# Layer 1's second Kronecker product: each turn's result added to x by DVE straight from PSUM

## The chip, the cores and the metric

The kernel runs on one core of one Trainium2 chip. The metric is the device time in microseconds (us) of one execution; lower is better. Before the change it took 848.35 us (median of 3 executions, 847.81 to 849.49).

## The reference, cut to what matters

The kernel computes four residual layers over 64 sequences of 32 tokens of 128 features. Each layer is a recurrent or gated part followed by a feed-forward part, and the result is added to `x`. The change lies in layer 1's feed-forward part, a mixture of 64 experts whose matrices are Kronecker products: eight tokens form one row of 32 x 32 values, the router picks two experts per row, and the row is multiplied from both sides.

```python
def kmoe(x_flat, W_router, A, B, scale, bias, d_in1, d_in2, d_out1, d_out2, top_k):
    logits = x_flat @ W_router.T
    vals, idx = jax.lax.top_k(logits, top_k)
    probs = jax.nn.softmax(vals, axis=-1)
    xs = x_flat.reshape(-1, d_in1, d_in2)
    Ag = A[idx]
    Bg = B[idx]
    Y = jnp.einsum('nkoi,nij,nkpj->nkop', Ag, xs, Bg)
    out = jnp.einsum('nkop,nk->nop', Y, probs).reshape(-1, d_out1 * d_out2)
    return out * scale + bias
h = kmoe(x_flat, W_up, A_up, B_up, scale_up, bias_up, D1, D2, F1, F2, TOP_K)
h = jax.nn.gelu(h, approximate=False)
y = kmoe(h, W_down, A_down, B_down, scale_down, bias_down, F1, F2, D1, D2, TOP_K)
...
x = x + _L1_ffn_ref(_L1_cond_ref(x, cond_1024, ...), ...)
x = x + _L2_ffn_ref(_L2_cond_ref(x, ...), ...)
```

`kmoe` runs twice: the first product (up, 32 x 32 to 64 x 64) and the second product (down, 64 x 64 to 32 x 32). The second one's result plus `bias_down` is added to `x`, and layer 2 starts from that `x`.

## The kernel before, in words

`x` stays on the chip as a tile of 128 partitions (features) by 32 tokens by 64 sequences. Each stage is a block: every engine runs its own list of instructions, waits on semaphores inside the block, and all engines meet at a barrier at its end. Layer 1's feed-forward part is this row of blocks: `kron_start`, the first routing (`kron_route`) and gather of expert matrices (`kron_gather`), the first product (`kron_up`), a second routing and gather, and the second product (`kron_down`). After it `gated_scan` starts layer 2: its SyncE (SP) loads weights, its TensorE (PE) multiplies them with `x`, and its DVE, ACT and POOL work on the results.

Both products run in 16 turns, written by the class `Turns`: turns 0 to 3 written out, turns 4 to 15 in a hardware loop of two turns per pass (`Fori`, an even and an odd turn), and then the last steps written out. Inside such a loop the semaphore values to wait for and the addresses depend on the loop counter, so they are computed in registers. `freed` (line 652 when called in a loop) is a wait for a buffer to come free.

A step `s` of `kron_down`, engine by engine:

- POOL copies a turn of the hidden values `H` into `hs` (line 975). After its 16 turns it adds `bias_down` to `x` in four adds of 128 x 512 (line 981).
- ACT copies the gathered matrices of the turn into `ga` and `gb` (lines 1060 and 1063), and then copies the result of turn `s - 3` out of the PSUM tile `pr` into `y` (line 1068). `y` is the SBUF tile `rows`, which the first product has finished with by then.
- PE waits for all it needs (lines 991 to 1000), then issues three groups of matmuls: `pr` of turn `s - 3` (line 1002), `pv` of turn `s` (line 1010) and `py` of turn `s - 1` (line 1021). The wait at line 995 is for `vs` of turn `s - 1`, which `py` needs.
- DVE multiplies `pv` by the router's probabilities into `vs` (line 1032), and masks `py` of turn `s - 1` into `ym` (line 1040), from which PE makes `pr` two steps later.

After the last turn DVE waits for all the copies and for POOL's bias adds, and adds `y` to `x` in four adds of 128 x 512 (line 1053). They are chained by a semaphore. `y` is read with a step of 8 elements, because it holds the eight tokens of a row side by side, while `x` holds the sequences side by side.

In `kron_up` POOL spreads the input rows (line 867), PE works through three groups of matmuls a turn, DVE multiplies twice a turn (line 918 with 512 elements per partition, line 927 with 1024), and ACT copies matrices and applies the activation (lines 942 and 947). POOL is done there after its 16 turns.

## Time and profile before

| What | Value |
|---|---|
| median of 3 executions | 848.35 us (847.81 to 849.49) |
| the profiled execution's own time | 848.24 us |
| its span, first to last instruction | 846.3 us |
| PE busy in the span | 666.9 us, 79% |
| DVE busy | 468.0 us, 55% |
| ACT busy | 371.5 us, 44% |
| POOL busy | 289.2 us, 34% |
| `kron_down`, PE's first matmul to the start of `gated_scan` | 466.8 to 525.3 us of the span |

The profiled execution took 2 us more than its span, for what lies before its first and after its last instruction; it stands 0.1 us below the median. Busy shares are means over many blocks with different limits, so for a change in one block the timeline of that block is what to read: there each row is one instruction or several alike merged, with its start, its length, its engine and line, and, in brackets, how long the engine had been idle and what ended that. PEld is PE's loading of weights, which overlaps PE's matmuls; an engine's name with a q is its sequencer, which runs the register, branch and semaphore instructions.

### The profile page before, as it was taken

What the parts mean: (1) busy time and instruction counts of PE and PEld (TensorE: products, weight loads), DVE (VectorE), ACT (ScalarE), POOL (GpSimd) and SP (SyncE); (2) the same over time, 40 slices, a digit from 0 to 9 for tenths busy, and PEclk for the clock granted to TensorE, in tenths of its full rate; (3) what the DMA queues carried; (4) which work ended last, traced back from release to release, by engine and by line L of the source; (5) the groups of instructions that cost most, each with busy time, mean ns of one, the idle gap of its engine ahead of it and who ended that gap; (6) DMA issues with size and microseconds to landing.
All of it is one profiled execution on the core that took longest, in us unless ns stands there. A gap on an engine that the chain in (4) does not pass through costs nothing. (4 is left out here: it accounts for less than half of the span.)

```text
span 846.3 us, 18560 instructions
## 1 busy us (share of the span) xinstructions
PE 666.9 (79%) x7451; PEld 492.1 (58%) x7451; DVE 468.0 (55%) x935; ACT 371.5 (44%) x702; POOL 289.2 (34%) x407
## 2 busy tenths in 40 slices
PE   4999799999999826499977775904069957899988
PEld 2566577777777625488777653204048746656544
DVE  3566878887866435555418344885023323564664
ACT  2667677877777313523308441441014411132332
POOL 5999528696800000143100444480740051000000
PEclk9999999999999857989998898955569977699999
DMA  6530170321000010020000001703120110313225
GB/s 207 140 120 1 30 207 16 89 62 51 1 1 1 1 31 7 19 87 0 1 2 8 3 0 26 277 0 97 43 79 26 39 47 13 74 29 101 65 61 125
DMA packets 28676, 46.25 MB, mean 55 GB/s; under 512 B 4320, under 2 KB 15584, under 8 KB 27968
## 3 DMA queue, kind: packets, MB, share of 16 engines
q1 hardware_dynamic: 27584, 43.22, 17.7%
q0 software_dynamic: 1024, 2.10, 0.9%
q8 instruction: 46, 0.75, 0.4%
q14 instruction: 22, 0.18, 0.1%
HBM read 40.06 MB, written 5.25 MB: 54 GB/s over the span
## 5 line engine op out<-in xcount | busy, mean ns | idle before, releaser
L541 DVE TENSOR_TENSOR front_hlo<-front_a,front_hhi 128x512 fp32r<-128x512 f32 x144 | 114.1, 795 | 52.8 <-ACT front_hhi L448 51.5
L441 ACT ACTIVATE front_a<-front_up,front_b 128x512 f32<-128x512 f32 x144 | 98.9, 687 | 34.7 <-PE front_up L296 27.2
L448 ACT CAST front_hhi<-front_a 128x512 fp32r<-128x512 f32 x144 | 88.0, 611 | 0.0
L294 PE MATMUL front_y<-front_hhi,front_whi 128*128 128x512 f32 x144 | 59.1, 410 | 8.9 <-DVE front_hlo L541 8.7
L294 PE MATMUL front_up<-front_thi,front_whi 128*128 128x512 f32 x144 | 63.1, 438 | 2.1 <-DVE front_tlo L496 2.1
L295 PE MATMUL front_up<-front_tlo,front_whi 128*128 128x512 f32 x144 | 57.7, 401 | 0.0
L296 PE MATMUL front_up<-front_thi,front_wlo 128*128 128x512 f32 x144 | 57.7, 401 | 0.0
L296 PE MATMUL front_y<-front_hhi,front_wlo 128*128 128x512 f32 x144 | 57.0, 396 | 0.0
L295 PE MATMUL front_y<-front_hlo,front_whi 128*128 128x512 f32 x144 | 56.9, 395 | 0.0
L975 POOL TENSOR_TENSOR down_hs<-kron_H,zero 128x512 f32<-128x512 f32 x16 | 21.1, 1322 | 81.4 <-SPq L62 56.8
L1665 PE MATMUL back_y<-back_hb,sorted_ew 128*128 128x512 f32 x80 | 41.6, 606 | 2.3 <-DVE back_hb L1847 2.3
L294 PEld LDWEIGHTS front_y<-front_hhi,front_whi 128*128 128x128 f32 x144 | 27.0, 188 | 23.2 <-DVE front_hlo L541 17.5
L867 POOL TENSOR_TENSOR tables_space<-kron_rows,kron_cst 128x512 f32<-128x512 f32 x16 | 20.3, 1273 | 58.5 <-PE up_px L884 31.0
L1568 POOL DMA_INDIRECT back_rows<-from_slot,sorted_pos x16 | 15.2, 949 | 61.4 <-DMA from_slot<-sorted_yT 56.8
L947 ACT ACTIVATE kron_H<-up_ph 128x512 f32 (+1 forms) x16 | 17.1, 1068 | 42.9 <-PE up_ph L907 42.9
L1398 PE MATMUL e_glu<-sorted_w,e_hsT 128*128 x92 | 33.5, 492 | 1.0 <-DVE e_hsT L1474 1.0
L1460 ACT ACTIVATE e_a<-e_glu 128x352 f32<-128x352 f32 x23 | 10.7, 463 | 53.3 <-PE e_glu L1398 53.3
L1101 POOL CAST kron_twice<-kron_cst 128x128 bf16<-128x128 f32 x1 | 0.3, 291 | 96.5 <-POOLq L62 96.5
L294 PEld LDWEIGHTS front_up<-front_thi,front_whi 128*128 128x128 f32 x144 | 27.4, 190 | 9.7 <-DVE front_tlo L496 2.2
L907 PE MATMUL up_ph<-tables_space,up_gb 64*64 64x128 f32 x512 | 32.2, 274 | 0.0
L1698 ACT ACTIVATE back_zr<-back_rec 128x128 f32<-128x128 f32 x32 | 8.9, 277 | 51.4 <-PE back_rec L1598 51.4
L296 PEld LDWEIGHTS front_up<-front_thi,front_wlo 128*128 128x128 f32 x144 | 27.5, 191 | 6.7
(320 smaller groups left out, 1626.5 us busy)
## 6 DMA issues: line engine op xcount, KB each, us to landing
front_gate<-gate_rows SPq DMA_DIRECT2D x8, 1024.0 KB, 15.1
back_gate<-gate_rows SPq DMA_DIRECT2D x8, 1024.0 KB, 11.8
front_raw<-in_e_w SPq DMA_DIRECT2D x9, 512.0 KB, 4.4
sorted_w<-in_e_wp SPq DMA_DIRECT2D x8, 544.0 KB, 7.6
front_raw<-in_k_tab SPq DMA_DIRECT2D x4, 1024.0 KB, 4.8
kdn_wdown<-in_k_wdown SPq DMA_DIRECT2D x1, 2048.0 KB, 8.6
by_slot<-sorted_empty SPq DMA_DIRECT2D x1, 1472.0 KB, 14.0
from_slot<-sorted_yT SPq DMA_DIRECT2D x5, 256.0 KB, 2.3
```

Source lines behind the costliest of these rows:

```text
L294: nc.tensor.matmul(out, left[0], right[0], start=start, stop=False)
L295: nc.tensor.matmul(out, left[0], right[1], start=False, stop=False)
L296: return nc.tensor.matmul(out, left[1], right[0], start=False, stop=stop)
L441: nc.scalar.activation(a[:, u % 3, :], up[:, u % 3, :], ACT.Gelu_apprx_tanh, bias=b1[:, u % UNITS:u % UNITS + 1]).then_inc(s_act, 1)
L448: nc.scalar.copy(hhi[:, u % 3, :], a[:, u % 3, :]).then_inc(s_hi, 1)
L541: tt(hlo[:, u % 3, :], a[:, u % 3, :], hhi[:, u % 3, :].bitcast(F32), ALU.subtract).then_inc(s_lo, 1)
L867: nc.gpsimd.tensor_tensor(xm[:, j, :, :].rearrange("p b (n q t) -> p (b n) q t", n=4, q=4), rows[:, bass.ds(s * 32 * BPT, 32 * BPT)].rearr ...
L907: last = nc.tensor.matmul(ph[half, j, b * P:(b + 1) * P], gb[half, j, b, k * E64:(k + 1) * E64], vd[half, j, b, k, :], start=False, stop=( ...
L947: nc.scalar.activation(H[:, :, bass.ds(v * W, W)].rearrange("p o w -> p w o"), ph[:, j, :].rearrange("p (w o) -> p w o", w=W), ACT.Gelu).t ...
L975: nc.gpsimd.tensor_tensor(hs[:, j, :, :], H[:, :, bass.ds(s * 2 * BPT, 2 * BPT)].rearrange("p o w -> p w o"), zero[:].rearrange("p (w o) - ...
L1398: last = nc.tensor.matmul(glu[:, j % 2, part, 0:F], hsT[:, j, :], weight(e, part * F, F), start=True, stop=True)
L1665: nc.tensor.matmul(y[:, k % 2, :], EW[:, col:col + P], hb[:, w % 3, :], start=i == 1, stop=i == PER_TILE - 1).then_inc(s_down, 1)
```

## The change

Four things change. POOL's four bias adds move from the end of `kron_down` to the end of `kron_up`. ACT's copies of `pr` into `y` are gone. DVE gets a third instruction in each step of `kron_down`: it adds `pr` of turn `s - 3`, read from PSUM, to that turn's piece of `x`, 128 partitions by 16 sequences by 8 tokens; the four large adds at the end are gone. And DVE's steps of `kron_down` are all written out, without the hardware loop, because the piece of `x` is chosen by number. The semaphore `s_y`, which tells PE that a `pr` buffer is free, is now raised by DVE's add.

```diff
--- before.py
+++ after.py
@@ -833,7 +833,7 @@
             scale_and_mask(dve)
 
 
-def kron_up(nc, K, bias, rows, GA, GB, prob, H, fetch, space):
+def kron_up(nc, K, bias, x, bias_down, rows, GA, GB, prob, H, fetch, space):
 
 
 
@@ -871,6 +871,9 @@
                         K["mq"][:, 0:32].rearrange("p (o q t) -> p o q t", o=1, q=4).to_broadcast([P, 4 * BPT, 4, 8]),
                         ALU.mult).then_inc(s_xm, 1)
             turns.run(pool, step)
+            for tb in range(TB):
+                xs = x[:, tb * 8:(tb + 1) * 8, :]
+                nc.gpsimd.tensor_tensor(xs, xs, bias_down[:].rearrange("p (t o) -> p t o", o=1).to_broadcast([P, 8, N]), ALU.add)
 
         @block.tensor
         def _(pe):
@@ -949,7 +952,7 @@
             turns.run(act, step)
 
 
-def kron_down(nc, K, zero, bias, x, GA, GB, prob, H, y):
+def kron_down(nc, K, zero, x, GA, GB, prob, H):
 
 
 
@@ -976,10 +979,6 @@
                         hs[:, j, :, :], H[:, :, bass.ds(s * 2 * BPT, 2 * BPT)].rearrange("p o w -> p w o"),
                         zero[:].rearrange("p (w o) -> p w o", w=1).to_broadcast([P, 2 * BPT, E64]), ALU.add).then_inc(s_hs, 1)
             turns.run(pool, step)
-            for tb in range(TB):
-                xs = x[:, tb * 8:(tb + 1) * 8, :]
-                nc.gpsimd.tensor_tensor(xs, xs, bias[:].rearrange("p (t o) -> p t o", o=1).to_broadcast([P, 8, N]),
-                                        ALU.add).then_inc(s_hs, 1)
 
         @block.tensor
         def _(pe):
@@ -1042,15 +1041,15 @@
                         py[:, i, 0:32 * BPT].rearrange("p (b o j) -> p b o j", b=BPT, o=1).to_broadcast([P, BPT, 4, 32]),
                         K["mns"].rearrange("p (o c j) -> p o c j", o=1, c=4).to_broadcast([P, BPT, 4, 32]),
                         ALU.mult).then_inc(s_ym, 1)
-            turns.run(dve, step)
-            dve.wait_ge(s_y, Turns.COUNT)
-            dve.wait_ge(s_hs, Turns.COUNT + TB)
-            link = K["dve_chain"].on(dve)
-            for tb in range(TB):
-
-                v = y[:, tb * BANK:(tb + 1) * BANK].rearrange("p (n t) -> p t n", t=8)
-                xs = x[:, tb * 8:(tb + 1) * 8, :]
-                link(nc.vector.tensor_tensor(xs, xs, v, ALU.add))
+                v = s - 3
+                if live(v):
+                    dve.wait_ge(s_pr, v + 1)
+                    tb, n = v // 4, v % 4 * 4 * BPT
+                    xs = x[:, tb * 8:(tb + 1) * 8, n:n + 4 * BPT].rearrange("p t n -> p n t")
+                    nc.vector.tensor_tensor(xs, xs, pr[:, i, 0:32 * BPT].rearrange("p (n t) -> p n t", t=8), ALU.add).then_inc(s_y, 1)
+
+            for s in range(Turns.COUNT + 3):
+                step(s, s % 2)
 
         @block.scalar
         def _(act):
@@ -1062,10 +1061,6 @@
                     freed(act, s_py, s)
                     nc.scalar.copy(gb[:, j, :, :].rearrange("p w o -> p (w o)"),
                                    GB[:, bass.ds(s * W, W), :].rearrange("p c o -> p (c o)")).then_inc(s_gb, 1)
-                v, i = s - 3, (j + 1) % 2
-                if live(v):
-                    act.wait_ge(s_pr, v + 1)
-                    nc.scalar.copy(y[:, bass.ds(v * 32 * BPT, 32 * BPT)], pr[:, i, 0:32 * BPT]).then_inc(s_y, 1)
             turns.run(act, step)
 
 
@@ -1116,7 +1111,7 @@
             kron_gather(nc, "gu", K, (0, 1), hotT, (GA, GB), 4, finish, 0, split)
         with Memory(nc, "kdn") as q:
             wdown = q.sb("wdown", [P, E64, E64])
-            kron_up(nc, K, bias_parts, rows, GA, GB, prob, H, (wdown[:], d["k_wdown"]), table_space)
+            kron_up(nc, K, bias_parts, x, bias_down, rows, GA, GB, prob, H, (wdown[:], d["k_wdown"]), table_space)
 
             def mats_down(pe, emit):
                 for o in range(E64):
@@ -1129,7 +1124,7 @@
         GAd = GA[:].rearrange("p c o -> p (c o)").rearrange("p (c o) -> p c o", o=32)
         GBd = GB[:].rearrange("p c o -> p (c o)").rearrange("p (c o) -> p c o", o=32)
         kron_gather(nc, "gd", K, (3, 2), hotT2, (GAd, GBd), 2, finish, 1)
-        kron_down(nc, K, S["zero"], bias_down, x, GAd, GBd, prob2, H, rows)
+        kron_down(nc, K, S["zero"], x, GAd, GBd, prob2, H)
 
 
 def split_bias(nc, link, bias, parts):
```

How this moves instructions. Ahead of the change, DVE's loop in `kron_down` (line 1032 makes `vs`, line 1040 makes `ym`; L652, L1030 and the ISA rows are register work) reads so, from the loop's first register instruction to the odd turn's `vs`:

```order
L638 ISA
L652 REGISTER_ALU [waits down_pv]
L1032 ISA [waits down_py]
L1032 TENSOR_TENSOR down_vs<-down_pv,kron_prob 128x512
L652 REGISTER_ALU [waits down_py]
L1040 TENSOR_TENSOR down_ym<-down_py,kron_cst 128x512 [waits down_pr]
L1030 REGISTER_ALU
L1032 ISA [waits down_py,down_pv]
L1032 TENSOR_TENSOR down_vs<-down_pv,kron_prob 128x512
```

The even turn has a register instruction and an ISA row between the wait for `pv` and the multiply, the odd turn an ISA row that itself waits. Behind that, from the odd turn's `ym` to the block's end on DVE, the kernel before reads:

```order
L1040 TENSOR_TENSOR down_ym<-down_py,kron_cst 128x512 [waits down_pr,down_py]
L638 REGISTER_ALU
L638 COMPARE_AND_BRANCH
L1040 TENSOR_TENSOR down_ym<-down_py,kron_cst 128x512 [waits down_pr,down_py]
L1053 TENSOR_TENSOR x<-x,kron_rows 128x512 [waits down_hs,down_y]
L1053 TENSOR_TENSOR x<-x,kron_rows 128x512 [waits dve_chain] x3
L62 UNCONDITIONAL_BRANCH [waits dve_chain]
```

These are the loop's end, the last turn's `ym`, and the four large adds, which wait for POOL (`down_hs`) and for ACT's copies (`down_y`). The changed kernel's DVE in the same block has, from the last turn's `vs` to the block's end (line 1031 makes `vs`, 1039 `ym`, 1049 is the new add):

```order
L1031 TENSOR_TENSOR down_vs<-down_pv,kron_prob 128x512 [waits down_py,down_pv]
L1039 TENSOR_TENSOR down_ym<-down_py,kron_cst 128x512 [waits down_pr,down_py]
L1049 TENSOR_TENSOR x<-x,down_pr 128x16x8 [waits down_pr]
L1039 TENSOR_TENSOR down_ym<-down_py,kron_cst 128x512 [waits down_pr,down_py]
L1049 TENSOR_TENSOR x<-x,down_pr 128x16x8 [waits down_pr] x3
L62 UNCONDITIONAL_BRANCH
```

The first three rows are also what each written-out turn looks like: no register instruction is left, and an add stands behind each `ym`; after the last `ym` three small adds remain where four large ones stood. On POOL, from `kron_up`'s loop to the second product's first rows, the changed kernel reads:

```order
L867 ISA [waits up_px]
L867 TENSOR_TENSOR tables_space<-kron_rows,kron_cst 128x512
L638 REGISTER_ALU
L638 COMPARE_AND_BRANCH
L876 TENSOR_TENSOR x<-x,kron_bias_down 128x512 x4
L62 UNCONDITIONAL_BRANCH
L973 UNCONDITIONAL_BRANCH [waits barrier_Pool_Activation_PE_DVE_SP_gather]
L978 TENSOR_TENSOR down_hs<-kron_H,zero 128x512 x2
```

The four bias adds (line 876) stand behind `kron_up`'s last spread of rows and ahead of the barrier, and wait for no semaphore.

## Rows read from the trace of the kernel before

**Rows 1.** Timeline, second product, 497.5 to 505 us: start, length, engine, line, instruction, idle.

```profile
498.77 1.15 PE L1010 MATMUL down_pv<-down_ga,down_hs 64*64 64x64 f32 x32
...
500.16 0.69 DVE L1032 TENSOR_TENSOR down_vs<-down_pv,kron_prob 128x512 f32<-128x512 f32 x1 [2.04 <-PE down_pv L1010]
...
501.41 0.64 PE L1002 MATMUL down_pr<-down_ym,kron_cst 128*32 128x128 f32 x8 [0.71 <-DVE down_vs L1032]
501.98 1.15 PE L1010 MATMUL down_pv<-down_ga,down_hs 64*64 64x64 f32 x32
...
503.06 0.85 PE L1021 MATMUL down_py<-down_gb,down_vs 64*32 64x32 f32 x64
503.28 0.69 DVE L1032 TENSOR_TENSOR down_vs<-down_pv,kron_prob 128x512 f32<-128x512 f32 x1 [1.77 <-PE down_pv L1010]
503.95 0.69 DVE L1040 TENSOR_TENSOR down_ym<-down_py,kron_cst 128x512 f32<-128x512 f32 x1
...
504.67 0.64 PE L1002 MATMUL down_pr<-down_ym,kron_cst 128*32 128x128 f32 x8 [0.76 <-POOL down_hs L975]
```

**Rows 2.** Timeline, the same block, written-out turn 3.

```profile
476.01 1.15 PE L1010 MATMUL down_pv<-down_ga,down_hs 64*64 64x64 f32 x32
...
477.21 0.69 DVE L1032 TENSOR_TENSOR down_vs<-down_pv,kron_prob 128x512 f32<-128x512 f32 x1 [1.10 <-PE down_pv L1010]
```

**Rows 3.** Single lines, PE's sequencer, 500.2 to 504.7 us: count, ns, starts.

```profile
L991 PEldq ALU_OP  x1: 32/32/32, 500.4 to 500.4; - x1
...
L995 PEldq EVENT_SEMAPHORE  x1: 51/51/51, 500.9 to 500.9; - x1
...
L638 PEldq COMPARE_BRANCH  x1: 208/208/208, 503.7 to 503.7; - x1
L638 PEldq FUSED_REGOPS  x1: 44/44/44, 504.0 to 504.0; - x1
...
L652 PEldq ALU_OP  x3: 32/32/36, 504.2 to 504.5; - x3
```

**Rows 4.** Timeline, end of the second product and start of the scan.

```profile
518.54 0.69 DVE L1040 TENSOR_TENSOR down_ym<-down_py,kron_cst 128x512 f32<-128x512 f32 x1 [0.87 <-PE down_py L1021]
...
519.38 0.64 PE L1002 MATMUL down_pr<-down_ym,kron_cst 128*32 128x128 f32 x8 [0.30 <-DVE down_ym L1040]
520.08 0.27 ACT L1068 COPY kron_rows<-down_pr 128x128 f32<-128x128 f32 x1 [0.68 <-PE down_pr L1002]
520.38 4.42 DVE L1053 TENSOR_TENSOR x<-x,kron_rows 128x512 f32<-128x512 f32 x4 [1.15 <-ACT kron_rows L1068]
...
525.65 0.43 SPq L1185 DMA_DIRECT2D scan_b<-in_l_b  x1
...
527.82 1.22 PE L1199 MATMUL scan_pre<-x,scan_w 128*128 128x512 f32 x1 [7.80 <-DMA scan_b<-in_l_b]
```

**Rows 5.** Groups by line, DVE, whole span (count | busy us, mean ns | idle); last, one line.

```profile
L832 DVE COPY kron_GB<-gu_out 128x512 f32<-128x512 f32 x16 | 16.9, 1117 | 11.8 <-PE gu_out L808 11.7
...
L1053 DVE TENSOR_TENSOR x<-x,kron_rows 128x512 f32<-128x512 f32 x4 | 4.3, 1078 | 1.3 <-ACT kron_rows L1068 1.1
...
L1254 DVE TENSOR_TENSOR scan_f<-scan_f,scan_r 128x512 f32<-128x512 f32 x4 | 2.8, 692 | 0.1
...
L1282 DVE TENSOR_TENSOR e_eq<-e_y,e_mx 128x128 f32<-128x128 f32 x1 | 0.3, 291 | 0.0
...
L744 DVE COPY kron_hotT<-ru_hotT x4: 725/939/941, 324.9 to 326.4; 128x128 bf16<-128x128 bf16 x4
```

**Rows 6.** Single lines (ns min/median/max, first and last start), then timeline from 511 us.

```profile
L867 POOL TENSOR_TENSOR tables_space<-kron_rows,kron_cst x16: 1258/1275/1282, 357.3 to 407.3; 128x512 f32<-128x512 f32 x16
...
L918 DVE TENSOR_TENSOR tables_space<-up_px,kron_cst x16: 680/691/693, 359.4 to 415.1; 128x512 f32<-128x512 f32 x16
...
L1251 DVE SCALAR_TENSOR_TENSOR scan_r<-scan_f,scan_i x4: 693/1540/1764, 532.4 to 548.7; 128x512 f32<-128x512 f32 x4
...
511.08 4.04 POOL L981 TENSOR_TENSOR x<-x,kron_bias_down 128x512 f32<-128x512 f32 x4
...
513.16 0.69 DVE L1032 TENSOR_TENSOR down_vs<-down_pv,kron_prob 128x512 f32<-128x512 f32 x1 [2.05 <-PE down_pv L1010]
```


## The prediction, made before the changed kernel ran

> **What bounds the kernel now.** I read the timeline of the second product first, then the sequencer's own instructions, then the block's end, then the groups by line for the price of an add. Busy shares don't help: PE is the busiest engine, but the change touches no matmul.
>
> In the loop of the second product one turn takes 504.67 - 501.41 = 3.26 us [rows 1]. PE's `pr` starts at 501.41, `pv` at 501.98, ending 1.15 later at 503.13; DVE starts `vs` at 503.28 and ends it at 503.97; PE starts the next turn at 504.67. DVE had been idle 1.77 and 2.04 us ahead of its `vs` [rows 1], so DVE is no bound as an engine; it matters only as a link between `pv` and PE's next turn. Two things are to be seen.
>
> First, the link is slow in the loop. In the even turn 10 `pv` ends at 498.77 + 1.15 = 499.92 and `vs` starts at 500.16, 0.24 us later; in the odd turn 11 it is 503.28 - 503.13 = 0.15 us [rows 1]. In turn 3, which is written out, it is 477.21 - 477.16 = 0.05 us [rows 2]. The difference is the register work that stands between wait and multiply in the loop.
>
> Second, PE feels this only in every other turn. At the start of the odd turn 11 PE's sequencer has its first register instruction at 500.4 and the next one, on line 995 (the wait for `vs`), at 500.9 [rows 3]; the `vs` it needs, the even turn's, ends at 500.16 + 0.69 = 500.85 [rows 1]. So PE waits for DVE there, some 0.4 us. At the start of the even turn 12 the sequencer goes through its branch at 503.7 (0.21 us long), register work at 504.0 and three more from 504.2 to 504.5 without a hole [rows 3], while `vs` was done at 503.97. There PE is held by its own sequencer. (The profile names POOL's `hs` as the releaser at 504.67; that `hs` is a turn older and had long been done.)
>
> At the end, the last `ym` ends at 518.54 + 0.69 = 519.23, `pr` follows at 519.38, ACT's copy at 520.08, and the four adds from 520.38 to 524.80 [rows 4]. Nothing runs beside these adds, and SP issues the scan's weights only after them (the second of the two at 525.65), which PE's next matmul at 527.82 waits for [rows 4]. So from 519.23 to 524.80, 5.57 us, everything waits for this tail.
>
> **The change part by part.**
>
> *Price of one small add.* No row shows a DVE add from PSUM onto `x` with 16 x 8 elements at this step: consecutive elements of `x` lie 64 elements, 256 bytes, apart. A plain 128 x 128 two-input operation with one input from PSUM takes 0.291 us [rows 5]. Steps cost extra: the old add, which reads `y` at a step of 8, takes 1.078 against 0.692 for a plain one of 512 [rows 5], 0.10 more per 128 elements; a copy that writes 512 elements at 256 bytes apart takes 1.117 [rows 5], 0.11 more per 128 over the same 0.692. The new add both reads and writes `x` with such steps: 0.39 if these overlap, 0.50 if they add up. I take 0.43. Below it cannot cost less than the plain 0.29. From above the dearest row of this size is a 128 x 128 scatter of two-byte elements, 0.94 us at most [rows 5]; the new add moves whole words, so the four-byte rows are nearer, and 0.94 is kept for the range.
>
> *The adds inside the loop.* Thirteen stand behind `ym` in steps 3 to 15, one a turn, at a place where DVE idles 1.77 us or more. Price 0: the idle time covers them up to 1.77 us each. PE's wait for a free `pr` buffer now hangs on the add two turns back, which DVE finishes well over a turn earlier. ACT's 16 copies go; ACT's remaining copies feed PE earlier than needed, so this gives 0 too.
>
> *Fixed cost of small operations.* The rows give 0.692 - 0.291 = 0.40 us for 384 elements, so 0.157 us of each operation is fixed [rows 5]; sixteen adds pay 2.5 us of it where four paid 0.6. The Trainium skill, "VectorE: DVE Perf Modes", section on the TRN2 errata, advises tiling to 512 elements or more so that the fixed latency is paid seldom; by that rule alone the change costs 1.9 us of DVE time, and if DVE were the bound the sum below would shrink by it. By the idle time ahead of `vs`, all but the last adds are covered.
>
> *The loop written out.* `vs` starts 0.05 instead of 0.24 us after `pv` in even turns, and 0.05 instead of 0.15 in odd ones. PE uses it at the start of odd turns only: 5, 7, 9, 11, 13 and 15, six times 0.19 = 1.1 us gained. PE has 0.4 us of wait there to give, so all of it arrives. Bounds: 0 if something hidden holds PE, and 12 turns, 6 x 0.19 + 6 x 0.10 = 1.7 us, if even turns gain too.
>
> *The tail.* After the last `ym` DVE adds turn 13 (0.43), which frees the buffer that the last `pr` needs; `pr` follows 0.15 us after a DVE end (519.23 to 519.38 before), and from its start to its reader's is 0.70 us (to 520.08) [rows 4]; turn 14's add fits beside it; turn 15's takes 0.43. Sum 2 x 0.43 + 0.85 = 1.71 us against 5.57: 3.9 us gained. With 0.29 it is 4.1, with 0.94 2.8.
>
> *POOL's bias adds.* They take 4.04 us [rows 6]. At their new place POOL is done with its rows at 407.3 + 1.3 = 408.6, so the adds end by 412.6, while DVE still starts a multiply of the same block at 415.1 [rows 6]. Price 0 either way; at the old place they were hidden too (511.08 to 515.12, [rows 6]).
>
> *Behind the block.* The scan's loads, matmuls and barrier follow from the block's end and move with it; price 0.
>
> Sum: 3.9 + 1.1 = 5.0 us. Against the profiled execution's 848.24 us this gives 843.2; its time stands 0.1 below the median, so against the median the forecast is **843.3 us**, 0.6% faster.
>
> **Rivals.**
>
> *PE keeps its pace* (chance 0.13). Only the tail gains: 848.35 - 3.9 = 844.5 us. For it: in even turns the sequencer is the limit already. Against it: line 995 starts right after `vs` ends.
>
> *A dear add* (0.12). At 0.94 us it still fits in the loop, and the tail gains 2.8: 848.35 - 2.8 - 1.1 = 844.4 us; with no gain in the loop 845.5.
>
> *The add holds up `vs`* (0.02). It stands in front of the next `vs` in DVE's queue, so beyond 1.8 us each microsecond is paid in twelve turns and twice in the tail. It is slower than before from an add of about 1.96 us (12 x 0.16 + 2 x 1.96 + 0.85 - 5.57 - 1.1 = 0); at 2.5 us it costs 8.4 + 0.3 - 1.1 = 7.6, so 855.9 us. Against it: the dearest row is 0.94.
>
> *POOL blocks DVE in the first product* (0.04), the rival on the slow side. In the scan one and the same DVE operation of 512 elements takes 0.693 at best and 1.764 at worst [rows 6], the worst beside POOL's two-input work. If the bias adds did this to the first product's multiplies, 512 + 1024 elements a turn, each turn touched would cost 3 x 1.07 = 3.2 us on the path from PE through DVE to PE. Turns come every (415.1 - 359.4) / 15 = 3.7 us, so the adds, stretched themselves, touch two or three: +6.4 or +9.6, and 849.8 or 853.0 us. It is slower than before once the cost passes 5.0 us, in the second turn. Against it: beside the same four adds, DVE's multiply at 513.16 took its usual 0.69 [rows 6]. The Trainium skill, "SBUF — State Buffer", section on who interferes with whom, says that a DVE instruction with at most one SBUF input does not contend with GpSimd and one with two does; `vs` and the first product's multiplies read one input from PSUM, so by that rule the cost is 0, and the row at 513.16 agrees.
>
> *The saved time is lost again behind the block* (0.07). Some later wait that did not move with the block swallows it: 848.35 us, no change. Against it: the scan's loads are issued after the barrier [rows 4].
>
> **How the numbers follow.** The forecast has what is left, 0.62. It, the first and the second rival lie within 842.0 to 845.5 us: the low end is 848.35 - 4.1 - 1.7 = 842.5 and 0.5 for the spread of the median, the high end the dear add without gain in the loop. That leaves 0.13 outside. A measurement of this kernel can tell 0.2%, 1.7 us, from no change. Faster 0.88 (0.62 + 0.13 + 0.12, and 0.01 of the last rival, where only part is lost), same 0.08 (the other 0.06 of it, and POOL's block over two turns, 0.02), slower 0.04 (three turns, 0.02, and the held-up `vs`, 0.02).
>
> **What would show it.** In the changed profile: the add's mean near 0.43 us; DVE idle ahead of `vs` still over 1 us; `vs` 0.05 us behind `pv` in every turn; odd turns 0.19 us shorter, even ones as they were; from the last `ym`'s end to the last add's end 1.7 us; POOL's bias adds from 408.6 with the first product's multiply on line 918 (then 921) at 0.69 us; the scan's first matmul some 5 us earlier, at 522.8. Turns longer than 3.26 us, or multiplies in the first product above their length, would make it wrong.

## The result, and the profile after

| | before | after |
|---|---|---|
| median of 20 executions each, taken together | 850.01 us (847.39 to 857.44) | 846.91 us (845.08 to 850.20) |
| ratio | 1 | 0.9949, 95% interval 0.9931 to 0.9968 |
| profiled execution, its span | 848.24, 846.3 us | 845.58, 843.7 us |
| `kron_down`: first `pv` matmul to the scan's first matmul | 61.05 us | 55.67 us |
| last layer: first `back_misc` to first `back_up` matmul | 51.01 us | 53.78 us |

The change makes the kernel 0.5% faster. By the ratio that is 4.3 us of 850.01, between 2.7 and 5.9; 5.0 was forecast. The medians differ by only 3.1 us: seven of before's twenty executions took 853 us or more and none of after's over 850.2, and the means, 851.2 and 846.9, differ by 4.3 as the ratio does. The time itself, 846.91, lies above the range (842.0 to 845.5) and 3.6 us above the forecast; 1.7 of these come from the kernel before, at 850.01 in place of 848.35.

Inside the block the trace after reads almost as the prediction said. In its timeline (start, length, engine, line, instruction, idle; the other engines' rows left out) one odd and one even turn stand against [rows 1]:

```profile
500.87 0.65 PE L1001 MATMUL down_pr<-down_ym,kron_cst 128*32 128x128 f32 x8 [0.51 <-DVE down_vs L1031]
...
501.00 0.41 DVE L1049 TENSOR_TENSOR x<-x,down_pr 128x128 f32<-128x128 f32 x1
...
501.44 1.15 PE L1009 MATMUL down_pv<-down_ga,down_hs 64*64 64x64 f32 x32
...
502.64 0.69 DVE L1031 TENSOR_TENSOR down_vs<-down_pv,kron_prob 128x512 f32<-128x512 f32 x1 [1.24 <-PE down_pv L1009]
...
504.18 0.64 PE L1001 MATMUL down_pr<-down_ym,kron_cst 128*32 128x128 f32 x8 [0.81 <-POOL down_hs L978]
504.75 1.15 PE L1009 MATMUL down_pv<-down_ga,down_hs 64*64 64x64 f32 x32
...
505.95 0.69 DVE L1031 TENSOR_TENSOR down_vs<-down_pv,kron_prob 128x512 f32<-128x512 f32 x1 [1.54 <-PE down_pv L1009]
```

`pv` ends at 501.44 + 1.15 = 502.59 and `vs` starts at 502.64: 0.05 us, and again 0.05 in the next turn. The new add at 501.00 lies beside PE's `pr`, and DVE is still idle for 1.24 and 1.54 us ahead of `vs`. The last turns and the start of the scan, against [rows 4]:

```profile
517.66 0.69 DVE L1039 TENSOR_TENSOR down_ym<-down_py,kron_cst 128x512 f32<-128x512 f32 x1 [0.59 <-PE down_py L1020]
518.27 0.66 DVE L1049 TENSOR_TENSOR x<-x,down_pr 128x128 f32<-128x128 f32 x2
...
518.68 0.64 PE L1001 MATMUL down_pr<-down_ym,kron_cst 128*32 128x128 f32 x8 [0.49 <-DVE x L1049]
519.39 0.37 DVE L1049 TENSOR_TENSOR x<-x,down_pr 128x128 f32<-128x128 f32 x1 [0.46 <-PE down_pr L1001]
...
520.42 0.42 SPq L1180 DMA_DIRECT2D scan_b<-in_l_b  x1
...
522.61 1.22 PE L1194 MATMUL scan_pre<-x,scan_w 128*128 128x512 f32 x1 [3.29 <-DMA scan_b<-in_l_b]
```

From the end of the last `ym` (517.66 + 0.69 = 518.35) to the end of the last add (519.76) 1.41 us pass; before it was 5.57. The last `pr` is released by an add, turn 13's, as the prediction had it. SP's load and the scan's first matmul come about as far behind the end as before: 519.76 to 522.61 is 2.85 us, before 524.80 to 527.82, 3.02.

Single lines of the profile after (count: ns min/median/max, first and last start) show the price of the new add, POOL's moved bias adds and the first product's multiplies beside them:

```profile
L1049 DVE TENSOR_TENSOR x<-x,down_pr x16: 361/394/405, 478.9 to 519.4; 128x128 f32<-128x128 f32 x16
...
L876 POOL TENSOR_TENSOR x<-x,kron_bias_down x4: 1041/1042/1043, 409.2 to 412.2; 128x512 f32<-128x512 f32 x4
...
L921 DVE TENSOR_TENSOR tables_space<-up_px,kron_cst x16: 680/692/692, 360.0 to 415.7; 128x512 f32<-128x512 f32 x16
```

What follows the block did not simply move with it. In the last layer the profiled execution took 2.77 us longer than before's, and that is what the larger part of the experiments is about.

### The profile page after: what moved, and what is told of

Its sections match the earlier page's. It is cut to its first block and busy times, and to the rows that moved or that the text cites. A ratio compares the mean times of both kernels' runs of the same rounds, so it can differ in the third digit from the quotient of the medians.

```text
span 843.7 us, 18499 instructions
## 1 busy us (share of the span) xinstructions
PE 668.9 (79%) x7451; PEld 495.3 (59%) x7451; DVE 467.0 (55%) x947; ACT 366.3 (43%) x686; POOL 291.8 (35%) x407
## 5 line engine op out<-in xcount | busy, mean ns | idle before, releaser
L541 DVE TENSOR_TENSOR front_hlo<-front_a,front_hhi 128x512 fp32r<-128x512 f32 x144 | 110.6, 769 | 54.3 <-ACT front_hhi L448 52.5
L978 POOL TENSOR_TENSOR down_hs<-kron_H,zero 128x512 f32<-128x512 f32 x16 | 21.2, 1325 | 76.1 <-SPq L62 52.3
L1415 PE MATMUL e_y<-sorted_rw,h 128*128 128x8 f32 x32 | 7.0, 361 | 31.0 <-PEq L62 31.0
```

The lines of the kernel that those rows point to most:

```text
L541: tt(hlo[:, u % 3, :], a[:, u % 3, :], hhi[:, u % 3, :].bitcast(F32), ALU.subtract).then_inc(s_lo, 1)
L978: nc.gpsimd.tensor_tensor(hs[:, j, :, :], H[:, :, bass.ds(s * 2 * BPT, 2 * BPT)].rearrange("p o w -> p w o"), zero[:].rearrange("p (w o) - ...
```

## Experiments

Two questions: is the gain made of the parts that the prediction names, and is part of it lost again behind the block? In the table "block" is `kron_down` as above and "last layer" the stretch from `back_misc` to `back_up`, both from the profiled execution; the median stands beside that of before's executions on the same chip.

| kernel | block, us | last layer, us | median, us | before there, us | ratio, 95% interval |
|---|---|---|---|---|---|
| before, again | 61.31 | 51.01 | 851.55 | 850.69 | 0.9995, 0.9975 to 1.0015 |
| after, again | 55.42 | 53.25 | 846.84 | 850.69 | 0.9952, 0.9933 to 0.9972 |
| only DVE written out | 60.29 | 51.09 | 852.81 | 850.69 | 1.0017, 0.9997 to 1.0037 |
| only bias adds moved | 61.48 | 50.85 | 851.56 | 850.91 | 1.0009, 0.9988 to 1.0029 |
| after, DVE looped | 56.33 | 53.66 | 847.93 | 852.31 | 0.9950, 0.9927 to 0.9973 |
| after, add in four | 56.33 | 51.19 | 848.53 | 852.31 | 0.9966, 0.9941 to 0.9991 |
| after, late by 4 operations | 58.73 | 51.03 | 850.09 | 850.69 | 0.9991, 0.9976 to 1.0006 |
| after, late by 7 operations | 60.51 | 52.33 | 851.73 | 852.31 | 0.9994, 0.9969 to 1.0019 |
| after, PE written out | 55.97 | 51.10 | 849.58 | 852.31 | 0.9949, 0.9927 to 0.9970 |
| after, PE in a loop of four | 53.82 | 51.01 | 844.65 | 850.91 | 0.9932, 0.9907 to 0.9957 |
| after, fewer waits, add first | 51.74 | 51.01 | 841.29 | 850.91 | 0.9898, 0.9871 to 0.9924 |
| the same, PE in a loop of four | 51.67 | 50.88 | 840.15 | 850.45 | 0.9888, 0.9864 to 0.9913 |

### The parts of the gain

**DVE's steps written out, and nothing else** (an edit to before):

```diff
-            turns.run(dve, step)
+            for s in range(Turns.COUNT + 3):
+                step(s, s % 2)
```

> The kernel before with one part of the change alone: DVE's steps of the second product written out, nothing else. My account: the multiply starts 0.05 us behind its matmuls in every turn, the six odd turns get 0.19 us shorter each, the block 1.1 us shorter (up to 1.7), end time 0.1% better, hardly measurable. Rival (PE keeps its pace): block as long as before within 0.2 us.

The block became 0.8 to 1.0 us shorter than in the two traces of before so far (60.29 against 61.05 and 61.31). The predicted term was 1.1. The block also holds the written-out turns at its start, which this edit leaves as they were and which scatter: from `vs` of turn 0 to `vs` of turn 3 the three traces of before take 8.42, 8.63 and 8.73 us, this one 8.75. From turn 3's `vs` to turn 15's, the loop alone, it is 37.8 us against 39.1, so 1.3 less. The timed runs don't show the gain: their ratio, 1.0017, points the other way, its interval takes in 1, and the expected 0.999 lies just outside it.

**The reverse: after, with DVE's turns 4 to 15 in a loop again.** It runs four turns a pass, so that the piece of `x` can be addressed by a register.

```diff
-            for s in range(Turns.COUNT + 3):
-                step(s, s % 2)
+            for s in range(4):
+                step(s, s % 2)
+            with dve.Fori(1, 4) as q:
+                for j in range(4):
+                    looped(q * 4 + j, j, (q - 1) * 8 if j < 3 else q * 8, (j + 1) % 4 * 4 * BPT)
...
```

> After with DVE's turns 4 to 15 in a loop of four turns again, so that register work stands between its wait and its multiply; the adds stay with DVE. If writing out the loop gave 1.1 us as predicted, vs starts 0.15 to 0.25 us behind pv in looped turns, odd turns take 3.2 us in place of 3.02, and the stretch from the first down_pv matmul to the scan's first is 56.2 to 57 us against 55.4 to 55.7. If the loop cost nothing it stays within 55.2 to 55.9. Last layer, first back_misc to first back_up: theory A 50.5 to 54, theory B 52.5 or more, since the start is still some 4.5 us earlier than before.

The block is 0.66 and 0.91 us longer than in after's first two traces (56.33 against 55.67 and 55.42), and `vs` starts 0.15 to 0.26 us behind `pv` in the looped turns instead of 0.05. From turn 3's `vs` to turn 15's it is 38.9 us against 37.8 and 37.6. From both sides, writing DVE out gives 1.1 to 1.3 us in the loop, and 0.7 to 1.0 in the block with its scatter.

**Only the bias adds moved** (an edit to before: POOL's four adds stand at the end of `kron_up`'s POOL list, and DVE's wait for them in `kron_down` goes):

```diff
             turns.run(pool, step)
+            for tb in range(TB):
+                xs = x[:, tb * 8:(tb + 1) * 8, :]
+                nc.gpsimd.tensor_tensor(xs, xs, bias_down[:].rearrange("p (t o) -> p t o", o=1).to_broadcast([P, 8, N]), ALU.add)
...
-            dve.wait_ge(s_hs, Turns.COUNT + TB)
```

> The kernel before with only POOL's four bias adds moved into the first product. Predicted price: 0. First up_px matmul to first down_pv matmul as before, 107.6 to 108.9 us, with the multiplies of the first product at 0.69 and 1.22 us beside the adds; first down_pv to the scan's first as before, 61.0 to 61.4; timed 0.998 to 1.002. If the adds at the old place had held up the block's end, or hold up the first product at the new one, one of the two stretches changes by over 0.5 us.

The first product takes 107.64 us (before 108.11), the block 61.48: the price is nothing, as predicted.

**Each add split into four of 32 elements.**

```diff
-                    xs = x[:, tb * 8:(tb + 1) * 8, n:n + 4 * BPT].rearrange("p t n -> p n t")
-                    nc.vector.tensor_tensor(xs, xs, pr[:, i, 0:32 * BPT].rearrange("p (n t) -> p n t", t=8), ALU.add).then_inc(s_y, 1)
+                    for c in range(4):
+                        xs = x[:, tb * 8:(tb + 1) * 8, n + 4 * c:n + 4 * c + 4].rearrange("p t n -> p n t")
+                        last = nc.vector.tensor_tensor(xs, xs, pr[:, i, 32 * c:32 * c + 32].rearrange("p (n t) -> p n t", t=8), ALU.add)
+                    last.then_inc(s_y, 1)
```

> After with every turn's add split into four adds of 32 elements. By the row of an add (0.39 us for 128 elements, some 0.16 to 0.2 of it fixed) four of 32 take 0.85 to 1.0 us a turn. If DVE's idle time covers the adds in the loop, turns stay at 3.02 and 3.31 us, and only the end pays, where two adds stand on the path: the stretch from the first down_pv matmul to the scan's first is 56.3 to 57 us against 55.4 to 55.7. If the adds are on the path of PE's turns, twelve turns pay 0.5 each, and it is 61 us or more. Last layer, first back_misc to first back_up: theory A 50.5 to 54, theory B 52.5 or more.

Its group by line (busy us, mean ns, idle) and its last turns in the timeline:

```profile
L1050 DVE TENSOR_TENSOR x<-x,down_pr 128x32 f32<-128x32 f32 x64 | 8.9, 205 | 0.3 <-PE down_pr L1001 0.3
```

```profile
518.96 1.01 DVE L1050 TENSOR_TENSOR x<-x,down_pr 128x32 f32<-128x32 f32 x8
...
519.55 0.64 PE L1001 MATMUL down_pr<-down_ym,kron_cst 128*32 128x128 f32 x8 [0.67 <-DVE x L1050]
520.26 0.55 DVE L1050 TENSOR_TENSOR x<-x,down_pr 128x32 f32<-128x32 f32 x4 [0.29 <-PE down_pr L1001]
```

Turns stay at 3.01 and 3.31 us: DVE's idle time covers 8.9 us of adds as it covers 6.1. The block is 0.7 to 0.9 us longer, but only 0.35 of that is paid at its end: from the last `ym`'s end (518.36 + 0.69 = 519.05) to the last add's (520.81) it takes 1.76 us, in after 1.41. The rest lies outside the loop and this tail, in stretches that also differ between traces of one kernel (turn 0's `vs` to turn 3's: 8.78 us, in after's first two traces 8.64 and 8.43). A turn's four adds took 0.55 us, below the 0.85 to 1.0 expected: each is 205 ns long, but neighbours overlap, so each further one adds (0.55 - 0.205) / 3 = 0.115 us. The estimate had added up whole lengths.

### Is the gain lost again behind the block?

After's trace takes 53.78 us for a stretch of the last layer that took 51.01 before. Theory A: what the granted clock of PE is there changes from run to run, whatever the shift. Theory B: the earlier start itself costs it. **The two kernels again:**

> The kernel before, unchanged, once more. Theory A (the block's 5.4 us arrive, and the granted clock of later blocks scatters from execution to execution whatever the shift): same time as the kernel before, ratio 1.000 within 0.3%, and in the profile the first steps of the last layer need not look as in the first profile of the kernel before: the stretch from the first matmul of the last layer to its first add onto x may differ from that profile's 10.3 us by up to 3 us. Theory B (the earlier start itself costs some 2.5 us in the last layer): the same stretch comes out as before within 0.5 us, because nothing was shifted.

> The changed kernel, unchanged, once more. Theory A: ratio to the kernel before near 0.994 (5.0 to 5.4 us faster), the second product's block 5.4 us shorter than before in the profile, and the last layer's first steps not as slow as in the first profile in every execution. Theory B: ratio near 0.997 (2.5 us faster), and the last layer's first steps again some 2.5 us slower than in the kernel before.

Before took 51.01 us there once more, which both theories allow, and after's ratio, 0.9952 (0.9933 to 0.9972), takes in A's 0.994 and B's 0.997.

**The block made late** by chained DVE operations at its end whose result nobody reads, four of them (the block is 3.2 us longer than the mean of after's first two traces, 55.55) and then seven (5.0 us):

```diff
+            link = K["dve_chain"].on(dve)
+            for q in range(4):
+                link(nc.vector.tensor_tensor(vs[:, 0, :, :], vs[:, 1, :, :], vs[:, 1, :, :], ALU.add))
```

> The changed kernel with four chained DVE operations of 512 elements (2.9 us) that write a scratch tile at the end of the second product, so that all that follows starts 2.9 us later. Theory A: 2.9 us slower than the changed kernel, so 2.1 to 2.5 us (0.3%) faster than the kernel before. Theory B (the time given back depends on how early the last layer starts): less than 1.5 us slower than the changed kernel, or not slower at all.

> After with seven chained DVE operations of 512 elements at the block's end, so that it ends 5.1 to 5.5 us later, when before's ended: the stretch from the first down_pv matmul to the scan's first is 60.5 to 61.2 us. Theory A (the block's gain arrives, the last layer's clock scatters whatever the shift): timed, before's time, ratio 0.999 to 1.001 less or more 0.002; first back_misc to first back_up anything from 50.5 to 54. Theory B (the earlier start costs 2.5 us in the last layer): that stretch is 51.0 again, as in before, and the time is before's or up to 0.2 below.

In the medians the delay arrives: four operations make the kernel 850.09 - 846.84 = 3.25 us slower than after on the same chip, for 3.2 us, where B wanted less than 1.5. The ratios say about the same, 0.9991 against 0.9952, but their intervals leave some 2 us open. With seven the ratio is 0.9994: nothing clear of noise is left of the gain. That speaks for A. The traces first looked like B, with 53.78 and 53.25 in after and 51.0 in the four others. Then after with PE written out, whose block also ends 5 us early, showed 51.10, and with the add in four 51.19, while late by 7, whose block ends nearly as late as before's, showed 52.33. Last, **the unedited kernels once more**, after three times and before once, one profiled execution each:

> The changed kernel once more, for the last layer's stretch from the first back_misc to the first back_up matmul. It took 53.78 and 53.25 us in the two traces of this kernel so far, and 50.9 to 51.2 in ten of the twelve other kernels' traces. Theory A (the clock's return there scatters, whatever the shift): 51.0 in some of these three traces; with 4 long ones of 14 so far all three would be long with a chance of 0.03. Theory B' (this kernel's own timing makes it late): 53 or more in all three.

> As the first look: A 50.9 to 51.2 in some of the three, B' 53 us or more in all.

> As the first look: A 50.9 to 51.2 in some of the three, B' 53 us or more in all.

> The kernel before once more, same stretch: 51.01 us in both of its traces so far. A: 50.9 to 51.2, or 52 to 54 with a chance of some 0.3. B': 51.0.

After took 53.86, 53.86 and 50.93 us, before 53.57. Both kernels have both, so B, in the form that this kernel always loses it, falls. The windows of the last layer (us; busy time and count of PE, PEld, DVE, ACT and POOL; granted clock, 1.00 being 2.4 GHz and 0.50 1.2 GHz; DMA share; GB/s) show where a long one and a short one part. After, first trace, 53.78 us:

```profile
679.00:683.00 4.00, 0.03 (x1) 0.04 (x1) 0.00 (x0) 0.00 (x0) 2.88 (x4) 0.50 0.22 51
683.00:687.00 4.00, 4.00 (x24) 3.78 (x24) 0.69 (x1) 0.00 (x0) 3.08 (x4) 0.50 0.19 49
687.00:691.00 4.00, 3.16 (x29) 2.61 (x26) 0.99 (x6) 0.78 (x3) 3.08 (x4) 0.76 0.25 63
691.00:695.00 4.00, 3.16 (x24) 2.78 (x24) 0.99 (x6) 0.50 (x2) 3.09 (x4) 0.67 0.20 54
```

The same kernel, the last of its further profiles, 50.93 us:

```profile
677.10:681.10 4.00, 0.01 (x1) 0.02 (x1) 0.00 (x0) 0.00 (x0) 2.89 (x4) 0.50 0.18 51
681.10:685.10 4.00, 4.00 (x27) 3.81 (x28) 0.69 (x1) 0.22 (x1) 3.08 (x4) 0.64 0.17 49
685.10:689.10 4.00, 2.44 (x28) 1.86 (x26) 1.55 (x8) 0.78 (x4) 3.09 (x4) 1.00 0.21 64
689.10:693.10 4.00, 2.96 (x35) 2.52 (x36) 1.62 (x7) 0.78 (x3) 3.09 (x4) 1.00 0.20 57
```

In both PE has stood idle and the clock is at 0.50; then PE works without a break. Once the clock rises within those 4 us (mean 0.64) and holds 1.00 for the next 8; once it stays at 0.50 throughout and reaches 0.76 and 0.67 on average in the 8 us that follow. The matmuls are the same, so with the lower clock they take longer.

Four of the seven long traces look like after's first (53.66 to 53.86 us). The three others, after again, late by 7 and before's last, part from the short ones later: their clock comes back about as early, and then stays at 0.50 for longer. Some 24 to 32 us into the stretch, before's last trace:

```profile
707.50:711.50 4.00, 3.16 (x22) 2.50 (x20) 1.49 (x5) 0.50 (x2) 0.00 (x0) 0.50 0.00 0
711.50:715.50 4.00, 3.16 (x22) 2.65 (x21) 0.81 (x4) 0.50 (x2) 0.00 (x0) 0.50 0.00 0
```

and the short trace of after from above:

```profile
697.10:701.10 4.00, 2.46 (x25) 1.66 (x23) 1.71 (x7) 0.73 (x3) 0.00 (x0) 0.93 0.00 0
701.10:705.10 4.00, 3.42 (x22) 2.83 (x22) 1.14 (x5) 0.50 (x2) 0.00 (x0) 0.58 0.00 0
```

One thing separates the two kinds in all 18 traces: where the clock falls to 0.50, counted from the stretch's first matmul. The first 2 us from that matmul in after's first trace, its last one and before's last:

```profile
675.14:677.14 2.00, 1.40 (x6) 1.21 (x6) 0.68 (x4) 1.45 (x2) 0.51 (x1) 0.53 0.33 98
673.22:675.22 2.00, 1.03 (x6) 0.84 (x6) 1.04 (x6) 1.45 (x2) 0.51 (x1) 0.63 0.33 98
683.50:685.50 2.00, 0.85 (x6) 0.71 (x6) 1.22 (x7) 1.45 (x2) 0.51 (x1) 0.89 0.33 98
```

A mean of 0.53 says that the clock fell some 0.13 us behind the matmul's start, 0.63 says 0.52 us, 0.89 says 1.56. In the eleven short traces it falls 0.45 to 1.45 us behind, in five long ones 0.42 us or less, in the two others 1.56 and 1.58. These bounds were read from the same traces, two of them lie close together, and no run set the fall on purpose: it is a mark of the two kinds and not a shown cause. Nor does it clear the change. In the five traces of after the fall comes at 0.13 to 0.52 us, in the three of before at 0.73 to 1.56, so an earlier start that makes the longer stretch likelier is not excluded.

What stays open is how often each is met. Of the 13 traces of kernels with DVE's adds 6 are of the longer kind (52.3 us or more), of the 5 without them 1; that is too few to say that the change makes it likelier. The timed gains lie on average 1.1 us below what the traces' blocks gain in the ten kernels of the two tables that have the adds (against 61.26 us, the mean of before's three traces), but 1.5 below in the two that don't, so the timed runs don't mark this shortfall as the change's.

### What bounds the loop now

The even turn of after is held by PE's sequencer, as it was before. Single lines of after, PE's sequencer, 502.9 to 504.2 us:

```profile
L638 PEldq ALU_OP  x1: 32/32/32, 503.1 to 503.1; - x1
L638 PEldq COMPARE_BRANCH  x1: 207/207/207, 503.2 to 503.2; - x1
L638 PEldq FUSED_REGOPS  x1: 44/44/44, 503.5 to 503.5; - x1
...
L652 PEldq ALU_OP  x3: 32/32/36, 503.7 to 504.0; - x3
```

`vs` is done at 502.64 + 0.69 = 503.33, and `pr` starts only at 504.18, after the branch, the register work and the waits. **First try: PE's turns written out.**

```diff
-            turns.run(pe, step)
+            for s in range(Turns.COUNT + 3):
+                step(s, s % 2)
```

> After with PE's 19 turns of the second product written out, so that PE's sequencer has no branch and no register work. Theory S (in the looped kernel even turns of 3.31 us are held by PE's sequencer, and odd ones of 3.02 by its register work behind the wait for vs): turns get shorter than 3.0 us, both kinds alike, near pr 0.57 + pv 1.15 + 0.05 + vs 0.69 + some 0.2 to PE = 2.7 us; twelve turns gain 12 x (3.17 - 2.7) = 5 to 6 us, from the first down_pv matmul to the scan's first 49.5 to 51 us against 55.4 to 55.7 of after. Rival E (matmuls and their readers set the pace): even turns stay at 3.3, the stretch at 55 to 56 us. On the last layer's stretch from the first back_misc to the first back_up matmul: theory B (an earlier start gives back some 2.5 us there by the clock) wants 53 us or more; theory A (scatter, whatever the shift) allows 50.5 to 54.

Theory S missed, and rival E got its 55 to 56 us for another reason than it gave: the block takes 55.97 us, as with the loop, but its turns are not alike. Of the twelve that the loop had held, five take 2.77 to 2.83 us, so without branch and register work PE does nearly reach the pace that theory S named; the other seven, from 2.95 up, include four of 3.59 to 3.77. The timeline about a slow turn's start:

```profile
495.82 0.85 PE L1020 MATMUL down_py<-down_gb,down_vs 64*32 64x32 f32 x64
495.94 0.69 DVE L1032 TENSOR_TENSOR down_vs<-down_pv,kron_prob 128x512 f32<-128x512 f32 x1 [0.82 <-PE down_pv L1009]
...
497.78 0.64 PE L1001 MATMUL down_pr<-down_ym,kron_cst 128*32 128x128 f32 x8 [1.11 <-DVE x L1050]
```

and the row of the last wait ahead of that `pr`, among single lines:

```profile
L999 PEldq EVENT_SEMAPHORE  x1: 51/51/51, 496.8 to 496.8; - x1
```

The wait is over at 496.9, yet `pr` starts at 497.78. The add that is named as its releaser is a turn younger than the one that frees its buffer, so `pr` doesn't wait for it; in a quick turn `pr` follows the wait at once (500.49 to 500.55). The DMA view of 466 to 520 us (GB/s in 40 slices; queue, packets, MB, share) shows what differs:

```profile
GB/s 0 0 0 0 0 0 0 12 0 0 12 0 12 0 0 12 0 0 12 0 0 12 0 0 12 0 0 12 0 12 0 0 12 0 0 12 0 0 12 0
...
q8 instruction: 12, 0.20, 1.5%
```

Twelve transfers of some 16 KB of instructions (0.20 MB / 12) go on to the end of the block; after has none from 486 to 516 us. None runs in this hole, though: one runs from 495.15 to 496.55 us, and the next starts at 499.39. The Trainium skill, "Runtime: NRT & Kernel Launch", section on instruction fetch mechanics, says that instructions are refilled in blocks of 16 KiB, that crossing one is mostly hidden, and that unrolling is preferred. The size agrees with the row; hidden it was not here, if the 0.9 us hole comes of these transfers, and unrolling gained nothing. That the holes are waits for instructions is argued from the two views; no row names the cause.

**A body of four turns**, half the branches, without streaming in every turn:

```diff
-            turns.run(pe, step)
+            for s in range(4):
+                step(s, s % 2)
+            with pe.Fori(1, 4) as q:
+                for j in range(4):
+                    step(q * 4 + j, j % 2)
+            for s in range(Turns.COUNT, Turns.COUNT + 3):
+                step(s, s % 2)
```

> After with PE's looped turns in a body of four instead of two: half the branches, twice the instructions in the body. The written-out PE loaded 16 KB of instructions twelve times in the block and had single turns of 3.3 to 3.8 us beside turns of 2.77. If loading is what stretched them, and four turns still stay where two stayed, no instruction transfers show in the looped turns and every second branch goes: three turns shorter by 0.2 to 0.4 us, the stretch from the first down_pv matmul to the scan's first 54.4 to 55.2 against 55.4 to 55.7. If four turns are too many, instruction transfers go on through the loop, some turns take 3.4 us or more, and the stretch is 55.5 or more.

53.82 us, better than either side expected. The looped turns take 2.77 to 3.06 us, 3.28 behind a branch, and one, about the first branch back, 4.00; instruction transfers cease in the first pass, but for one at 504 us.

**Fewer waits, in a loop of two.** PE waits for `vs` twice and for `ym` twice in a step, once for a buffer and once for data; the later value includes the earlier. And in the last steps DVE's add of turn 13 goes ahead of the last `ym`.

```diff
                 if live(first):
                     pe.wait_ge(s_hs, s + 1)
                     pe.wait_ge(s_ga, s + 1)
-                    freed(pe, s_vs, s)
                 if live(second):
-                    pe.wait_ge(s_vs, second + 1)
                     pe.wait_ge(s_gb, second + 1)
-                    freed(pe, s_ym, second)
                 if live(third):
                     freed(pe, s_y, third)
                     pe.wait_ge(s_ym, third + 1)
+                if live(second):
+                    pe.wait_ge(s_vs, second + 1)
...
+                for part in (added, masked) if s >= Turns.COUNT else (masked, added):
+                    part()
```

> After with two edits. PE's turn drops two waits that another of its waits includes (vs for the pv buffer, ym for the py buffer), and waits for vs behind its other waits; in the last steps DVE puts the add of turn 13 ahead of the last ym. If PE's own sequencer sets the turns (theory S): a wait with its register work takes 0.1 to 0.2 us, so even turns go from 3.31 to 2.95 to 3.1 us and odd ones, where three waits no longer stand behind vs, from 3.02 to 2.75 to 2.9; six of each gain 2 to 3.6 us. The last pr no longer waits for an add: 0.3 to 0.5 us. First down_pv matmul to the scan's first: 51.5 to 53.2 us against 55.4 to 55.7 of after; timed 0.25 to 0.45% below after, ratio to before about 0.991. If readers and matmuls set the turns, only the last 0.3 to 0.5 us come: 55.0 to 55.3.

Its timeline, one pair of turns and the end:

```profile
498.29 0.64 PE L1001 MATMUL down_pr<-down_ym,kron_cst 128*32 128x128 f32 x8 [0.20 <-DVE down_vs L1031]
...
501.40 0.64 PE L1001 MATMUL down_pr<-down_ym,kron_cst 128*32 128x128 f32 x8 [0.61 <-DVE down_vs L1031]
...
504.09 0.65 PE L1001 MATMUL down_pr<-down_ym,kron_cst 128*32 128x128 f32 x8 [0.19 <-DVE down_vs L1031]
...
513.03 0.65 DVE L1052 TENSOR_TENSOR x<-x,down_pr 128x128 f32<-128x128 f32 x2
...
513.98 0.69 DVE L1040 TENSOR_TENSOR down_ym<-down_py,kron_cst 128x512 f32<-128x512 f32 x1 [0.31 <-PE down_py L1020]
...
514.82 0.64 PE L1001 MATMUL down_pr<-down_ym,kron_cst 128*32 128x128 f32 x8 [0.30 <-DVE down_ym L1040]
515.52 0.37 DVE L1052 TENSOR_TENSOR x<-x,down_pr 128x128 f32<-128x128 f32 x1 [0.56 <-PE down_pr L1001]
```

Turns of 501.40 - 498.29 = 3.11 us, with the branch, and of 504.09 - 501.40 = 2.69 stand where after has 3.31 and 3.02. The block is 3.7 to 3.9 us shorter than in after, inside the range expected, and the kernel takes 841.29 us, 1% below before (ratio 0.9898, where about 0.991 was expected, inside its interval). The releaser of the last `pr` is now `ym`, not an add; that gave 0.19 us (from the end of the last `ym`, 514.67, to 515.89 it is 1.22 us, after 1.41), less than the 0.3 to 0.5 expected. So it is PE's sequencer, not the matmuls and not DVE, that sets after's turns: two waits and their register work less, and three more moved from behind the wait for `vs` to ahead of it, are worth 0.2 us of each even turn and 0.33 of each odd one.

Both together, the last kernel:

> The version with fewer waits on PE and the add put first, with PE's loop body of four turns instead of two. With fewer waits the turns that hold no branch take 2.70 us and those behind the branch 3.06 to 3.11; a body of four makes three more of the looped turns branch-free: 3 x 0.37 = 1.1 us gained. The longer body loads more instructions on its first pass: in the version with four turns and all waits one turn took 4.00 us in place of 3.0, 1.0 us lost. If both hold, the stretch from the first down_pv matmul to the scan's first is 51.3 to 52.0 us against 51.74, and the time is that of the version with two turns within 0.15%. If the loading hides behind the shorter turns it is 50.5 to 51.0. First back_misc to first back_up: 50.8 to 54, as the runs so far scatter.

51.67 us, as the first case had it: turns of 2.61 to 2.70 us and 3.08 behind a branch, in the first pass up to 3.01, and two of 3.48 and 3.47 about the first branch back, which take the gain. The time, 840.15 us (ratio 0.9888), can't be told from that of the loop of two.

## Why the prediction was right and wrong

**The tail (forecast 3.9 us): right.** 5.57 - 1.41 = 4.16 us. The add cost 0.39 us where 0.43 was taken, and two in a row overlap: 0.66 for both.

**The loop (forecast 1.1 us): right.** By the single lines of `vs`, turn 15 starts 39.1 us after turn 3 in before (477.21 to 516.3) and 37.8 in after (477.54 to 515.3), 1.3 us less; the odd turn went from 3.21 to 3.02 us, the even one stayed at 3.3, held by PE's sequencer. The written-out DVE alone gave 1.3 over the same turns, its undoing took 1.1 to 1.2.

```profile
L1031 DVE TENSOR_TENSOR down_vs<-down_pv,kron_prob x16: 690/692/692, 468.9 to 515.3; 128x512 f32<-128x512 f32 x16
```

**The adds inside the loop and the bias adds (price 0): right.** Even 0.55 us of adds a turn left the turns as they were. POOL's bias adds ran from 409.2 to 413.2, 0.6 us later than forecast, and no multiply of 512 elements in the first product exceeded 0.692 us; the kernel with them alone moved cost nothing. The rule cited from the Trainium skill's page "SBUF — State Buffer", section on who interferes with whom, agrees with these rows.

**Behind the block (price 0): not refuted, and badly bounded.** In the profiled execution 2.77 of the block's 5.38 us are lost in the last layer; four of the five traces of the changed kernel show that. But the fifth doesn't, one of the three of before does too, and in the timed runs a delay of 3.2 us at the block's end costs 3.25. So it is not that the saved time is always lost again, as the last rival said. What the prediction lacked is that this stretch has two lengths, nearly 3 us apart, in either kernel, which a single trace of before can't show. By the mean block of its five traces, 55.56 us, the changed kernel gains 5.7 us, while the ratios give 4.3 and 4.1. Were the longer stretch met in four of five executions with the change and in one of three without, as in these traces, the change would lose some 0.47 x 2.8 = 1.3 us there; that is an estimate from eight traces, which can't show it.

**The sum against the median: here the prediction failed.** The step is the base, the forecast of 843.3 us taken from a median of 848.35, together with the "0.5 for the spread of the median" in the range. The base, 848.35, was the median of three executions; before's medians in this and the later comparisons, over 9 to 35 executions, were 850.01, 850.69, 852.31, 850.91 and 850.45. From 850.01 the same 5.0 us give 845.0, and the interval of the ratio, 844.1 to 847.3, holds that. So of the 3.6 us between forecast and median the base makes 1.7. The remaining 1.9 us between 845.0 and 846.91 are a smaller gain, 3.1 by the medians and 4.3 by the ratio in place of 5.0, and the interval of the ratio, 2.7 to 5.9 us, does not tell it from 5.0. The profiled execution, 848.24, was no typical one either: before's executions spread from 847 to 858 us, so a sum made against one of the fast ones needs 2 to 4 us above the forecast, not 0.5.

The rivals: the dear add fell (0.39 us), PE's keeping its pace fell (the loop gained 1.3), the held-up `vs` and the blocked multiplies did not occur.

## What to carry to other kernels

Before asking what an engine does for so long, ask what stands between two instructions on its queue: here DVE and PE were idle or waiting while sequencers computed semaphore values, and dropping two waits that other waits include, putting the one that ends last behind the others, and moving one add, gave 0.7 of what the whole change gave in the block (3.7 to 3.9 us against 5.4). A hardware loop's register work belongs ahead of the wait that ends last, not behind it; writing the loop out gained 1.1 to 1.3 us on DVE, with three instructions a turn, and gained nothing on PE, with over 200 (104 matmuls and as many weight loads a turn). And a forecast in absolute time needs the spread of the time over many executions: three runs that lie within 1.7 us of each other said nothing of the 10 us between the fastest and the slowest of twenty.

## What the runs showed of the hardware that was not expected

- DVE's small operations overlap when they follow each other without a wait: one add of 128 x 32 elements is 205 ns long, four take 0.55 us and eight 1.01; two of 128 x 128 take 0.66 where one takes 0.39.
- PE's written-out turns ran at 2.77 us at best and 3.77 at worst, with instruction transfers of 16 KB through the whole block, where the loop of two turns has none from 486 to 516 us.
- One kernel has two lengths for one stretch: 50.93 or some 53.8 us in the last layer. In four of the seven long traces the granted clock comes back to 1.00 (2.4 GHz) later than in the short ones, in three it stays at 0.50 (1.2 GHz) for longer further on; in the eleven short ones, and in none of the long, it had fallen 0.45 to 1.45 us behind the stretch's first matmul.
